# Embedding bags with a small MLP: seven groups of matmuls a half in place of eleven, and both PSUM banks of a counting step kept by one copy

## The chip, the cores and the metric

One core of one Trainium2 chip runs the kernel. The metric is the device time of one execution in microseconds, the median of several.

## The reference

There are 16 tables of 12,500 rows of 64 fp32 values, and 512 bags; a bag names 20 rows in every table. The mean of the 20 rows of each table, 16 x 64 values side by side, goes through a multilayer perceptron:

```
pooled = jax.vmap(lambda w, i: w[i].mean(axis=1), in_axes=(0, 1), out_axes=1)(emb, idx)
cat = pooled.reshape(B, -1)                 # 512 x 1024
h = jax.nn.relu(cat @ W0 + b0)              # 512 wide
h = jax.nn.relu(h @ W1 + b1)                # 256 wide
out = (h @ W2 + b2)[:, 0]
```

## The kernel before

**Two ways for the tables.** Four tables (and half of a fifth) are gathered: GpSimd issues 360 indirect DMAs of 128 rows each, 20 to a slot of `rows`, and VectorE adds up each slot (`sum_slot`, L469 to L478) when `slot_sums_in` (L100, L101) says so. GpSimd needs a slot again four slots later. The other tables, "dense", are read whole, and the bags are sums by matmul: `counts` says how often a bag names each row of a table, and the table times these counts is the sum.

**Halves.** For each of 12 dense tables `t` the bags are done in two halves `hb` of 258; in all there are 23 halves, numbered u = 2t + hb from 0 to 22 (the last table has one). A half is 98 table rows per partition, cut into seven pieces of 14. A piece's values are fp32 and are split into three bf16 terms: `hi` and `mid`, which lie side by side in `hi_mid` (weights of 128 columns), and `lo` (64 columns, two matmuls side by side in the array). So a half has 98 hi/mid matmuls (L750, `sum_hi_mid`) and 98 lo matmuls (L760, `sum_lo`), all with 258 moving columns, into one bank `ps_sum[hb]`.

**Counting.** The counts of the half that follows are made in the same stretch, in nine steps of five bag columns (the last has three), by matmuls of one-hot vectors (L716, `count`): each step writes two banks of PSUM, one for each of two row groups of the array, and there are three such pairs of banks. A burst is three steps, 30 matmuls (the third burst 26). Step s may start when the pair of step s - 3 has been copied ("kept") to `counts`, as int32 whose bytes are read as fp8 by the sums. The second bank's copy goes by VectorE (L435) except in steps 1, 4 and 7, the first bank's and those three by ScalarE (L586): 12 copies on ScalarE and 6 on VectorE, each of 490 values per partition (294 in step 8), written to every second place of `counts`.

**What else the engines do in a half.** VectorE: `rest` (L391) and `lo` (L397) of pieces, two instructions each; the one-hots of the half after next (`one_hots`, L403, 3 for h and 4 for q), which wait until all nine steps that read the old ones have been counted; slot sums; and the half's sum (`keep_sum`, L448), which waits for ScalarE's. ScalarE: `hi_mid` from `values` (L575) and from `rest` (L578), the weighing of the h one-hots (L568, `weigh`), and its part of the half's sum (L599). A piece k of the next table may be written only after lo k of the second half is done (`piece_used`), and it is needed by hi/mid k of the next first half, so all seven pieces are split in two stretches: some late in the second half and the others in the first half. SyncE loads a piece's values (L271) when the split of the piece three before it is done.

**The order.** Each engine's queue is written by hand, and this order is what the change moves: on TensorE `half` (L722 to L786), on ScalarE `first_half` and `second_half` (L622 to L653), on VectorE the loop over u (L480 to L517). TensorE starts a half only when all copies of its counts are done: `for k, steps in zip(kept, (STEPS, DVE_STEPS)): pe.wait_ge(k, (2 * t + hb + 1) * steps)`. After the last half come the layers of the perceptron in fp32 (L806 to L862), which also use the gathered bags.

## Time and profile before

| | |
|---|---|
| median of 3 runs | 542.47 us (542.33 to 542.82) |
| the profiled execution | 542.54 us |
| its span in the trace | 540.7 us |
| granted TensorE clock | 1.00 |
| TensorE busy | 519.4 us (96%), 6614 matmuls |
| VectorE busy | 463.4 us (86%) |
| ScalarE busy | 403.7 us (75%) |
| GpSimd busy | 391.6 us (72%) |

The span is what the trace covers; the metric is 1.8 us more for this execution. Busy times are shares of the whole span, and say nothing of which stage an engine is idle in. Matmuls are pipelined: one hi/mid matmul is shown with 281 ns and the next starts 0.12 us after it, so that lengths of groups are read from start to start of the groups.

### The profile page before, as it was taken

The numbers are of one execution on the slowest core, as the hardware profiler recorded it, in microseconds if no ns is written. First come the engines' busy times: TensorE is split into PE (matmuls) and PEld (weight loads), VectorE is DVE, ScalarE is ACT, GpSimd is POOL, SyncE is SP. The second block draws the span as 40 slices with busy tenths as digits, with TensorE's granted clock in tenths as the row PEclk, the third lists the DMA queues.
The fourth block names the chain that finished last, engine by engine and source line by source line (L and its number), as shares of the span: only waits on it lengthen the run. The fifth ranks groups of instructions, "written<-read, shape, count | busy, mean of one in ns | idle before, by whom it ended". The sixth has DMA issues, their size and how long they took to land.

```text
span 540.7 us, 16354 instructions
## 1 busy us (share of the span) xinstructions
PE 519.4 (96%) x6614; PEld 397.0 (73%) x6614; DVE 463.4 (86%) x698; ACT 403.7 (75%) x510; POOL 391.6 (72%) x376
## 2 busy tenths in 40 slices
PE   1689999999999999999999999999999999999998
PEld 0467777777777877777787877877778777877442
DVE  6899899999999899999899999899999889975200
ACT  5897797887778878778778778778778778772012
POOL 6777777777777777777777777777777777777200
DMA  7334424424334334334334244234234234358000
GB/s 215 94 92 129 125 61 127 128 59 126 95 92 129 94 93 125 92 93 127 88 96 125 61 115 135 62 99 145 60 96 145 71 92 130 84 136 179 13 0 0
DMA packets 28458, 54.45 MB, mean 101 GB/s; under 512 B 9603, under 2 KB 10883, under 8 KB 28420
## 3 DMA queue, kind: packets, MB, share of 16 engines
q1 hardware_dynamic: 16900, 42.11, 25.5%
q0 software_dynamic: 11520, 11.82, 11.1%
q8 instruction: 26, 0.43, 0.3%
q14 instruction: 12, 0.10, 0.1%
HBM read 53.90 MB, written 0.00 MB: 100 GB/s over the span
## 4 chain that ended last, share of the span: by engine, by line
PE 79%; DVE 14%; issue 4%; ACT 2%; DMA 1%; SPq 0%; DVEq 0%; ACTq 0%
PE ps_sum L750 42%; PE ps_sum L760 22%; PE ps_count L716 8%; PE ps_count L827 5%; DVE rest L391 3%; DVE onehot_h L403 3%; DVE counts L435 2%; DVE lo L397 2%; DVE onehot_q L403 2%; PE ps_sum L855 1%; DVE bag_rows L477 1%; ACT counts L586 1%; ACT onehot_h L607 1%; DMA idx_y<-in_r_idx 1%; PE ps_count L813 0%
## 5 line engine op out<-in xcount | busy, mean ns | idle before, releaser
L324 POOL DMA_INDIRECT rows<-in_L_rec_emb,idx_rows x360 | 388.0, 1078 | 109.7 <-issue 109.2
L750 PE MATMUL ps_sum<-counts,hi_mid 128*128 128x258 fp8e3 x2254 | 285.4, 281 | 3.6 <-ACT counts L586 2.1
L750 PEld LDWEIGHTS ps_sum<-counts,hi_mid 128*128 128x128 bf16 x2254 | 211.2, 97 | 67.3 <-issue 19.5
L586 ACT ACTIVATE counts<-ps_count 128x490 int32<-128x490 f32 (+1 forms) x276 | 159.1, 710 | 24.5 <-PE ps_count L716 24.3
L760 PE MATMUL ps_sum<-counts,lo 128*64 128x258 fp8e3 x2254 | 150.1, 281 | 0.0
L760 PEld LDWEIGHTS ps_sum<-counts,lo 128*64 128x64 bf16 x2254 | 118.5, 108 | 19.9 <-issue 11.0
L568 ACT ACTIVATE onehot_h<-onehot_h,worth 128x4312 bf16<-128x4312 bf16 x22 | 85.6, 3889 | 40.7 <-DVE onehot_h L403 40.7
L397 DVE TENSOR_TENSOR lo<-rest 128x448 bf16<-128x448 f32 x168 | 99.7, 634 | 2.9
L391 DVE TENSOR_TENSOR rest<-values 128x448 f32<-128x448 f32 x168 | 97.0, 617 | 0.7
L578 ACT ACTIVATE hi_mid<-rest 128x896 bf16<-128x896 bf16 x84 | 83.0, 988 | 17.9 <-DVE rest L391 17.9
L435 DVE CAST counts<-ps_count 128x490 int32<-128x490 f32 x138 | 82.8, 646 | 11.0 <-PE ps_count L716 10.9
L575 ACT ACTIVATE hi_mid<-values 128x896 bf16<-128x896 bf16 x84 | 82.8, 985 | 0.3
L403 DVE TENSOR_TENSOR onehot_q<-number,index_q 128x1536 bf16<-128x1536 bf16 x90 | 75.5, 896 | 0.0
L716 PE MATMUL ps_count<-onehot_h,onehot_q 60*128 60x98 bf16 x1978 | 60.5, 208 | 10.2 <-ACT onehot_h L604 3.4
L716 PEld LDWEIGHTS ps_count<-onehot_h,onehot_q 60*128 60x128 bf16 x1978 | 48.7, 95 | 26.9 <-issue 13.4
L403 DVE TENSOR_TENSOR onehot_h<-number,index_h 128x1372 bf16<-128x1372 bf16 (+2 forms) x68 | 58.7, 914 | 0.2
L477 DVE TENSOR_REDUCE bag_rows<-rows 128x64 f32<-128x1280 f32 x16 | 38.5, 2434 | 0.0
L448 DVE SCALAR_TENSOR_TENSOR dense_sum<-ps_sum,part_sum 64x258 f32<-64x258 f32 x23 | 11.6, 502 | 21.6 <-ACT part_sum L599 21.2
L670 ACT ACTIVATE hi_mid<-ps_count,bias 128x512 f32<-128x512 f32 x4 | 2.8, 688 | 27.8 <-PE ps_count L827 27.8
L827 PE MATMUL ps_count<-dense_sum,counts 128*128 128x512 f32 x48 | 21.4, 592 | 0.0
L599 ACT ACTIVATE part_sum<-ps_sum 64x258 f32<-64x258 f32 x23 | 8.8, 382 | 11.2 <-PE ps_sum L760 10.7
L827 PEld LDWEIGHTS ps_count<-dense_sum,counts 128*128 128x128 f32 x48 | 9.0, 190 | 11.0 <-issue 11.0
(43 smaller groups left out, 61.5 us busy)
## 6 DMA issues: line engine op xcount, KB each, us to landing
values<-in_L_rec_emb SPq DMA_DIRECT2D x84, 448.0 KB, 3.5
rows<-in_L_rec_emb,idx_rows POOLq DMA_INDIRECT x360
counts<-in_L_rec_W SPq DMA_DIRECT2D x2, 768.0 KB, 9.4
idx_y<-in_r_idx SPq DMA_DIRECT2D x2, 300.0 KB, 5.2
w<-in_L_rec_W SPq DMA_DIRECT2D x1, 512.0 KB
counts<-in_L_rec_W SPq DMA_DIRECT2D x1, 512.0 KB, 12.1
idx_in<-in_r_idx SPq DMA_DIRECT2D x1, 200.0 KB, 3.0
idx_y<-in_r_idx SPq DMA_DIRECT2D x2, 60.0 KB, 2.6
```

Source lines behind the costliest of these rows:

```text
L324: nc.gpsimd.indirect_dma_start(rows[:, g % SLOTS, j, :], None, emb_rows, bass.IndirectOffsetOnAxis(ap=idx_rows[:, t - TG0, n, j:j + 1].bit ...
L391: last = nc.vector.tensor_tensor(rest[:, k % 2, c], values[:, k % 3, c], values_hi[k % 3][:, c], ALU.subtract)
L397: last = nc.vector.tensor_tensor(lo[:, k, c], rest[:, k % 2, c], rest_hi[k % 2][:, c], ALU.subtract)
L403: return nc.vector.tensor_tensor(onehot[:, y0:y1, :, :], number[:, 0:n, :].rearrange("p (a n) e -> p a n e", a=1).to_broadcast([P, y1 - y0 ...
L435: nc.vector.tensor_copy(counts[hb][:, :, 2 * s * BS + 1:2 * (s * BS + n):2], count_bank(s)[1][:, 0:n * CH].rearrange("p (y h) -> p h y", h=CH)
L568: nc.scalar.activation(onehot_h[:], onehot_h[:], ACT.Copy, scale=worth[:, 0:1]).then_inc(onehot_h_weighed, 1)
L575: nc.scalar.activation(hi_mid[:, k, :, 0, :], values_hi[k % 3].rearrange("p (c d) -> p c d", d=D), ACT.Copy).then_inc(hi_made, 1)
L578: nc.scalar.activation(hi_mid[:, k, :, 1, :], rest_hi[k % 2].rearrange("p (c d) -> p c d", d=D), ACT.Copy).then_inc(mid_made, 1)
L586: last = nc.scalar.activation(counts[hb][:, :, 2 * s * BS + g:2 * (s * BS + n) - 1 + g:2], count_bank(s)[g][:, 0:n * CH].rearrange("p (y h ...
L716: last = nc.tensor.matmul(count_bank(s)[g][:, yy * CH:(yy + 1) * CH], onehot_q[64 * g:64 * g + F * J, (s * BS + yy) // 2, :, (s * BS + yy) ...
L750: nc.tensor.matmul(ps_sum[hb][:, 0:BH], hi_mid[:, k, c, :, :].rearrange("p a d -> p (a d)"), count_bytes[hb][:, k * PC + c, 0:F, :], start ...
L760: last = nc.tensor.matmul(ps_sum[hb][odd * D:(odd + 1) * D, 0:BH], lo[:, k, c * D:(c + 1) * D], count_bytes[hb][:, k * PC + c, 0:F, :], st ...
```

## The change

On TensorE, a half from half 1 on is hi/mid 0 to 3, burst, lo 0 to 3, burst, hi/mid 4 to 6, burst, lo 4 to 6. Before it was hi/mid 0-1, lo 0-1, burst, hi/mid 2-3, burst, lo 2-3, hi/mid 4, burst, lo 4, hi/mid 5-6, lo 5-6. The first half (t = 0, hb = 0) keeps eleven groups, with hi/mid 4 and lo 4 moved ahead of the third burst and lo 2-3 ahead of the second. A step's two banks are one PSUM tensor now and are kept by one copy, by ScalarE in steps 0, 2, 3, 4, 5, 6, 8 and by VectorE in steps 1 and 7. The splits of pieces, the bursts of copies, `find_qh`, the one-hots and slot sums stand at other places of the queues of VectorE and ScalarE.

```diff
-    ACT_STEPS = (1, 4, 7)
-    DVE_STEPS = STEPS - len(ACT_STEPS)
+    KEEPS = ((0, 2, 3, 4, 5, 6, 8), (1, 7))
...
-        return [g for g in range(NG) if min(2 * max(0, -(-(33 * g - 5) // 50)), NH) == u]
+        return [g for g in range(NG) if min(max(1, -(-(67 * g + 20) // 50)), NH) == u]
...
-        ps_count = [[psum(f"ps_count{k}_{g}") for g in range(2)] for k in range(BANKS)]
+        ps_pair = [ctx.enter_context(nc.psum_tensor(f"ps_count{k}", [P, 1024], F32)) for k in range(BANKS)]
+        ps_count = [[pair[:, 512 * g:512 * g + 512] for g in range(2)] for pair in ps_pair]
...
+        def pair_kept(hb, s):
+            n = min(BS, Y - s * BS)
+            return (counts[hb][:, :, 2 * s * BS:2 * (s * BS + n)].rearrange("p h (y g) -> p h y g", g=2),
+                    ps_pair[s % BANKS][:].rearrange("p (g c) -> p g c", g=2)[:, :, 0:n * CH]
+                    .rearrange("p g (y h) -> p h y g", h=CH))
...
@@ VectorE, keep
-                if s in ACT_STEPS:
+                if s not in KEEPS[1]:
                     return
-                nc.vector.tensor_copy(counts[hb][:, :, 2 * s * BS + 1:2 * (s * BS + n):2],
-                                      count_bank(s)[1][:, 0:n * CH].rearrange("p (y h) -> p h y", h=CH)
-                                      ).then_inc(kept[1], 1)
+                dst, src = pair_kept(hb, s)
+                nc.vector.tensor_copy(dst, src).then_inc(kept[1], 1)
...
@@ VectorE, the loop over u
+                if u == 0:
+                    split(0, 3)
+                    keep_burst(0)
+                    for k in (4, 5):
+                        split(0, k)
+                    keep_burst(1)
+                    split(0, 6)
+                elif hb == 0:
+                    split(t, 4)
+                    keep_burst(0)
+                    for k in (5, 6):
+                        split(t, k)
+                    keep_burst(1)
+                    for g in slot_sums_in(u):
+                        sum_slot(g)
+                else:
+                    for g in slot_sums_in(u):
+                        sum_slot(g)
+                    keep_burst(0)
+                    for k in (0, 1):
+                        if counting:
+                            split(t + 1, k)
+                    keep_burst(1)
+                    for k in (2, 3):
+                        if counting:
+                            split(t + 1, k)
+                if (t, hb) in ((1, 0), (2, 0)):
+                    find_qh(t)
                 keep_burst(2)
...
@@ ScalarE, first_half (t > 0) and second_half
+                    split(t, 4)
+                    if second_next:
+                        keep_burst(t, 1, 0)
+                    split(t, 5)
+                    split(t, 6)
+                    if second_next:
+                        keep_burst(t, 1, 1)
...
                     keep_burst(t + 1, 0, 0)
                     split(t + 1, 0)
+                    split(t + 1, 1)
                     keep_burst(t + 1, 0, 1)
-                    split(t + 1, 1)
+                    split(t + 1, 2)
                     keep_burst(t + 1, 0, 2)
-                    split(t + 1, 2)
+                    split(t + 1, 3)
...
@@ TensorE, half
+                    for k in range(4):
+                        sum_hi_mid(k)
+                    count_burst(0)
+                    for k in range(4):
+                        sum_lo(k)
+                    if part is not None:
+                        turn_indices(part)
+                    count_burst(1)
+                    for k in range(4, NP):
+                        sum_hi_mid(k)
+                    count_burst(2)
+                    for k in range(4, NP):
+                        sum_lo(k)
```

How instructions moved, at three places. First TensorE in the last half (u = 22), which has no counting; `ps_sum<-counts,hi_mid` are the hi/mid matmuls and `ps_sum<-counts,lo` the lo ones. Before:

```order
L750 MATMUL ps_sum<-counts,hi_mid 128x258 x28
L760 MATMUL ps_sum<-counts,lo 64x258 x28
L750 MATMUL ps_sum<-counts,hi_mid 128x258 x28
L760 MATMUL ps_sum<-counts,lo 64x258 x28
L750 MATMUL ps_sum<-counts,hi_mid 128x258 x14
L760 MATMUL ps_sum<-counts,lo 64x258 x14
L750 MATMUL ps_sum<-counts,hi_mid 128x258 x28
L760 MATMUL ps_sum<-counts,lo 64x258 x28
```

And of the change, the last half but one (seven rows) and the last (four):

```order
L773 MATMUL ps_sum<-counts,hi_mid 128x258 x56
L739 MATMUL ps_count<-onehot_h,onehot_q 128x98 x30
L783 MATMUL ps_sum<-counts,lo 64x258 x56
L739 MATMUL ps_count<-onehot_h,onehot_q 128x98 x30
L773 MATMUL ps_sum<-counts,hi_mid 128x258 x42
L739 MATMUL ps_count<-onehot_h,onehot_q 128x98 x26
L783 MATMUL ps_sum<-counts,lo 64x258 x42
L773 MATMUL ps_sum<-counts,hi_mid 128x258 x56
L783 MATMUL ps_sum<-counts,lo 64x258 x56
L773 MATMUL ps_sum<-counts,hi_mid 128x258 x42
L783 MATMUL ps_sum<-counts,lo 64x258 x42
```

Eight groups became four, and in a half with counts eleven became seven; the number of matmuls is the same.

Second, ScalarE in a second half (u = 3), from its first copy of counts to the half's sum. `counts<-ps_count_0` and `_1` are copies of the first and second bank, `hi_mid<-values` and `hi_mid<-rest` the two copies of a piece, `onehot_h<-onehot_h,worth` the weighing. Before:

```order
L586 ACTIVATE counts<-ps_count_0 128x98x5 x2
L586 ACTIVATE counts<-ps_count_1 128x98x5
L586 ACTIVATE counts<-ps_count_0 128x98x5
L575 ACTIVATE hi_mid<-values 128x14x64
L578 ACTIVATE hi_mid<-rest 128x14x64
L586 ACTIVATE counts<-ps_count_0 128x98x5 x2
L586 ACTIVATE counts<-ps_count_1 128x98x5
L586 ACTIVATE counts<-ps_count_0 128x98x5
L575 ACTIVATE hi_mid<-values 128x14x64
L578 ACTIVATE hi_mid<-rest 128x14x64
```

Now:

```order
L602 ACTIVATE counts<-ps_count 128x98x10 x2
L590 ACTIVATE hi_mid<-values 128x14x64
L593 ACTIVATE hi_mid<-rest 128x14x64
L590 ACTIVATE hi_mid<-values 128x14x64
L593 ACTIVATE hi_mid<-rest 128x14x64
L602 ACTIVATE counts<-ps_count 128x98x10 x3
L590 ACTIVATE hi_mid<-values 128x14x64
L593 ACTIVATE hi_mid<-rest 128x14x64
L602 ACTIVATE counts<-ps_count 128x98x10
L602 ACTIVATE counts<-ps_count 128x98x6
```

Four short copies of a burst became two or three long ones, and a second piece stands ahead of the second burst; one more piece (3) follows the rows shown, ahead of the weighing.

Third, VectorE in a first half (u = 2). `counts<-ps_count_1` is a copy of the second bank, `rest<-values` and `lo<-rest` are a piece, `bag_rows<-rows` a slot sum. Before:

```order
L391 TENSOR_TENSOR rest<-values 128x448 x2
L397 TENSOR_TENSOR lo<-rest 128x448 x2
L435 CAST counts<-ps_count_1 128x98x5 x2
L391 TENSOR_TENSOR rest<-values 128x448 x2
L397 TENSOR_TENSOR lo<-rest 128x448 x2
L435 CAST counts<-ps_count_1 128x98x5 x2
L391 TENSOR_TENSOR rest<-values 128x448 x2
L397 TENSOR_TENSOR lo<-rest 128x448 x2
L391 TENSOR_TENSOR rest<-values 128x448 x2
L397 TENSOR_TENSOR lo<-rest 128x448 x2
L435 CAST counts<-ps_count_1 128x98x5
L435 CAST counts<-ps_count_1 128x98x3
```

Now:

```order
L399 TENSOR_TENSOR rest<-values 128x448 x2
L405 TENSOR_TENSOR lo<-rest 128x448 x2
L443 CAST counts<-ps_count 128x98x10
L399 TENSOR_TENSOR rest<-values 128x448 x2
L405 TENSOR_TENSOR lo<-rest 128x448 x2
L399 TENSOR_TENSOR rest<-values 128x448 x2
L405 TENSOR_TENSOR lo<-rest 128x448 x2
L483 TENSOR_REDUCE bag_rows<-rows 128x64
```

A first half splits three pieces (4, 5, 6) in place of four, has one copy ahead of piece 5 and one at its end, and a slot sum goes ahead of the third burst's copy and the one-hots.

## Rows read from the trace of the kernel before

**Rows 1.** Windows, 60:480: PE, PEld, DVE, ACT, POOL busy us (instructions); clock, DMA share, GB/s
```profile
60.00:480.00 420.00, 419.07 (x5722) 332.18 (x5718) 395.16 (x593) 343.12 (x432) 327.08 (x305) 1.00 0.37 102
```

**Rows 2.** Timeline of TensorE, one half: start us, us, engine, line, operation, count
```profile
208.01 3.50 PE L750 MATMUL ps_sum<-counts,hi_mid 128*128 128x258 fp8e3 x28
211.44 1.84 PE L760 MATMUL ps_sum<-counts,lo 128*64 128x258 fp8e3 x28
213.21 3.50 PE L750 MATMUL ps_sum<-counts,hi_mid 128*128 128x258 fp8e3 x28
...
222.64 0.86 PE L716 MATMUL ps_count<-onehot_h,onehot_q 60*128 60x98 bf16 x30
223.43 1.84 PE L760 MATMUL ps_sum<-counts,lo 128*64 128x258 fp8e3 x28
225.21 1.84 PE L750 MATMUL ps_sum<-counts,hi_mid 128*128 128x258 fp8e3 x14
226.98 0.78 PE L716 MATMUL ps_count<-onehot_h,onehot_q 60*128 60x98 bf16 x26
227.68 1.01 PE L760 MATMUL ps_sum<-counts,lo 128*64 128x258 fp8e3 x14
228.63 3.50 PE L750 MATMUL ps_sum<-counts,hi_mid 128*128 128x258 fp8e3 x28
```

**Rows 3.** Groups by line and shape: busy us, mean ns of one; idle before
```profile
L324 POOL DMA_INDIRECT rows<-in_L_rec_emb,idx_rows x360 | 388.0, 1078 | 109.7 <-issue 109.2 <-DVE bag_rows L477 0.3 <-POOL idx_rows L315 0.2
...
L586 ACT ACTIVATE counts<-ps_count 128x490 int32<-128x490 f32 x253 | 150.4, 720 | 24.5 <-PE ps_count L716 24.3
...
L568 ACT ACTIVATE onehot_h<-onehot_h,worth 128x4312 bf16<-128x4312 bf16 x22 | 85.6, 3889 | 40.7 <-DVE onehot_h L403 40.7
...
L586 ACT ACTIVATE counts<-ps_count 128x294 int32<-128x294 f32 x23 | 13.8, 598 | 0.0
```

**Rows 4.** Timeline of ScalarE: four copies of counts, then a piece
```profile
244.13 2.39 ACT L586 ACTIVATE counts<-ps_count 128x490 int32<-128x490 f32 x4
246.31 1.00 ACT L575 ACTIVATE hi_mid<-values 128x896 bf16<-128x896 bf16 x1
247.14 1.00 ACT L578 ACTIVATE hi_mid<-rest 128x896 bf16<-128x896 bf16 x1
```

**Rows 5.** Timeline of VectorE: a piece, two copies, one-hots, slot sum, half's sum
```profile
238.14 1.16 DVE L391 TENSOR_TENSOR rest<-values 128x448 f32<-128x448 f32 x2
...
240.46 1.23 DVE L435 CAST counts<-ps_count 128x490 int32<-128x490 f32 x2
...
250.69 2.52 DVE L403 TENSOR_TENSOR onehot_h<-number,index_h 128x1568 bf16<-128x1568 bf16 x3
...
256.33 2.42 DVE L477 TENSOR_REDUCE bag_rows<-rows 128x64 f32<-128x1280 f32 x1
258.78 0.49 DVE L448 SCALAR_TENSOR_TENSOR dense_sum<-ps_sum,part_sum 64x258 f32<-64x258 f32 x1
```

**Rows 6.** Timeline of the tail: last gather, last slot sum, bank kept, split bags, first gathered layer
```profile
503.96 0.95 POOL L324 DMA_INDIRECT rows<-in_L_rec_emb,idx_rows  x1 [0.30 <-issue]
...
506.45 2.35 DVE L477 TENSOR_REDUCE split_rows<-rows 128x64 f32<-128x1280 f32 x1 [5.98 <-DMA rows<-in_L_rec_emb,idx_rows]
...
508.71 0.68 DVE L521 TENSOR_SCALAR gathered_sum<-ps_count 128x512 f32<-128x512 f32 x1
...
518.58 0.65 PE L822 MATMUL ps_sum<-identity,split_rows 128*64 128x128 f32 x4
...
519.16 3.70 PE L827 MATMUL ps_count<-gathered_sum,counts 128*128 128x512 f32 x8
```

**Rows 7.** Timelines, first half: VectorE's splits 2, 3 begin; TensorE's third burst, hi/mid 5, 6
```profile
28.08 1.15 DVE L391 TENSOR_TENSOR rest<-values 128x448 f32<-128x448 f32 x2
...
38.76 0.78 PE L716 MATMUL ps_count<-onehot_h,onehot_q 60*128 60x98 bf16 x26
...
40.44 3.50 PE L750 MATMUL ps_sum<-counts,hi_mid 128*128 128x258 fp8e3 x28
```

More of the change, by code:

```diff
@@ L581, in keep @@
             def keep(t, hb, s):
-                n = min(BS, Y - s * BS)
+                if s not in KEEPS[0]:
+                    return
                 act.wait_ge(counted, (2 * t + hb) * STEPS + s + 1)
-                for g in range(2 if s in ACT_STEPS else 1):
-                    last = nc.scalar.activation(counts[hb][:, :, 2 * s * BS + g:2 * (s * BS + n) - 1 + g:2],
-                                                count_bank(s)[g][:, 0:n * CH].rearrange("p (y h) -> p h y", h=CH),
-                                                ACT.Copy)
-                last.then_inc(kept[0], 1)
+                dst, src = pair_kept(hb, s)
+                nc.scalar.activation(dst, src, ACT.Copy).then_inc(kept[0], 1)
             def keep_sum(t, hb):
@@ L710, in count @@
                 if s >= BANKS:
-                    pe.wait_ge(kept[0], (2 * t + hb) * STEPS + s - BANKS + 1)
-                    pe.wait_ge(kept[1], (2 * t + hb) * DVE_STEPS + s - BANKS + 1 - sum(x <= s - BANKS for x in ACT_STEPS))
+                    for k, steps in zip(kept, KEEPS):
+                        before = sum(x <= s - BANKS for x in steps)
+                        if before or hb or not isinstance(t, int) or t > 0:
+                            pe.wait_ge(k, (2 * t + hb) * len(steps) + before)
                 for yy in range(n):
@@ L722, in half @@
             def half(t, hb, following, part=None):
[L729 to L730 removed]
+                for k, steps in zip(kept, KEEPS):
+                    pe.wait_ge(k, (2 * t + hb + 1) * len(steps))
                     pe.sem_inc(pe_gate, 1)
```

83 lines of the change are left out of this document (31 added, 52 removed).

## The prediction

> **What bounds the kernel now.** I read the busy time first. In the 420 us from 60 to 480 us TensorE is busy 419.1, VectorE 395.2, ScalarE 343.1 [rows 1]: TensorE has no idle time to give, so only less work or cheaper work on it can shorten this stretch. The timeline of TensorE shows what a half is made of: 28, 28, 28, 28, 14, 14 ... matmuls of two kinds with three bursts of counts between, and one half follows the other after 228.63 - 208.01 = 20.62 us [rows 2]. The tail is a second regime, of fp32 layers that begin when the last half is done; beside it GpSimd still issues gathers, until 504 [rows 6].
>
> The same rows price a border between two kinds. From its start to the next group's start, a hi/mid group takes 3.43 us with 28 matmuls (208.01 to 211.44) and 1.77 with 14 (225.21 to 226.98). So 14 matmuls cost 1.66 and the rest, 0.11, is the border. For lo it is 1.77 with 28 (211.44 to 213.21) and 0.95 with 14 (227.68 to 228.63): 0.82 and 0.13 [rows 2]. One hi/mid-to-lo border and one back cost 0.24 us; unrounded starts could make it 0.22.
>
> **Part 1, fewer groups on TensorE.** Seven groups instead of eleven: the number of matmuls, of borders to and from counts (H to C 2, C to L 2, L to C and C to H 1) stays, two borders H to L and two L to H go. That is 2 x 0.23 = 0.46 us a half. The order holds for halves 1 to 22, the last (without counts) going from eight groups to four, again two pairs; the very first half keeps eleven. 22 x 0.46 = **10.1 us less**. Ends: 22 x 0.44 = 9.7 and 22 x 0.48 = 10.6. All of it lies on the path, since nothing else ends there. A half is then 20.16 us: hi/mid to 6.75, counts to 7.54, lo to 10.97, counts to 11.77, hi/mid to 16.86, counts to 17.56, lo to 20.16.
>
> **Part 2, the copies out of PSUM.** Before, ScalarE makes 12 copies of 490 values a half (the last shorter), VectorE 6; four on ScalarE take 244.13 to 246.31, 0.545 each [rows 4], while a single one lasts 720 ns and one of 294 values 598 [rows 3]. Now a copy moves 980 values. No row shows a copy that takes its values by turns from two banks. Its price between starts is at least 0.545 + 490 x 0.62 ns = 0.85 us (slope of 294 to 490 [rows 3]) and, as the nearest upper end, 2 x 0.545 = 1.09. I take **0.96**, by the slope of the longest copy, 3889 ns for 4312 values against some 830 between starts for 896 [rows 3, 4], 0.85 to 0.90 ns a value, for the engine and not the place sets that. The Trainium skill, page ScalarE: Activation LUTs, section "Step-by-step: what each stage is for", puts every function at 0.833 ns an element; by it the pair would be 0.95, and no stall below would differ. On VectorE two copies last 1.23 together, the row at 240.46 [rows 5]; a pair I put at 1.05, between half of that, if the count of instructions were all, and 1.23. Per half ScalarE spends on copies what it did (12 x 0.545 = 6.5 before, 7 pairs of which the last is short, 6.4, now), VectorE 2.1 us in place of 3.6. None of that is on the path by itself.
>
> **Part 3, what the new order makes wait.** A piece's split takes VectorE 2.32 us (238.14 to 240.46), its one-hots 5.64 (250.69 to 256.33), of which the h part 2.5 [rows 5]; ScalarE needs two copies of about 0.83 per piece and 3.9 for the weighing [rows 3, 4]; a slot sum is 2.4 [rows 6]. I walk one pair of halves with these, times from the start of each half.
> - Second half (VectorE's last copy of the half before done at 18.5 of that half): one-hots h done at 0.9, weighing to 4.8, the half's sum, a step on ScalarE and then one on VectorE of 0.49 [rows 5], at 5.8, slot sum to 8.2, copy of step 1 to 9.2, splits 0 to 3 to 18.5, copy of step 7 to 19.5. ScalarE: steps 0, 2 to 9.1, pieces 0 and 1 (each held by VectorE's rest) to 13.5, steps 3 to 5 to 16.4, piece 2 to 18.1, steps 6, 8 to 19.85. The next half needs all copies at 20.16: **0.3 us to spare**.
> - First half: weighing ends 5.85, piece 4 to 8.9, steps 0, 2 to 10.75, pieces 5, 6 to 14.5, steps 3 to 5 to 17.4, landed 17.55. TensorE wants the bank of step 5 for step 8 at 17.3: **0.3 us late**. What is queued behind it on TensorE is step 8, lo 4 to 6 and the next half. ScalarE's weighing waits for VectorE's one-hots, not for that.
> Where the second half has no slot sum (five of its eleven), VectorE is 0.8 earlier and nothing is late. Six late ones at 0.1 to 0.3 make **1.0 us** (0 to 3).
>
> **Part 4, the first half.** Its eleven groups stay, but the third burst comes after lo 4 and the copies of steps 3 to 5 come behind piece 5 on ScalarE. Third burst before: 38.76 [rows 7]. VectorE's splits 2 and 3 begin at 28.08 before [rows 7], and now 0.4 later, as the prologue's copy of step 7 waits for longer ones: 28.5 + 3 x 2.32 + 1.05 = 36.5 for splits 2 to 4 and a copy, and piece 5's rest at 37.7; ScalarE's mid 5 ends 38.6, and steps 3 to 5 follow to 41.5. The burst is over at 41.9 where it and lo 4 were over at 40.4 before [rows 7]. **1.4 us more** (0.5 to 2). The prologue itself is hidden behind the weighing of half 1.
>
> **Sum.** -10.1 + 1.0 + 1.4 = -7.7 against the profiled 542.54 (span 540.7 and 1.8 around it, and 0.07 above the median 542.47, which I ignore): **534.8**. The granted clock is 1.00 [rows 1] and TensorE gets no longer rests, so no term for it. The weights of the first layer are loaded when half 21 is over, as before; relative to TensorE nothing moves.
>
> **Rivals.**
> - *The gathers end it.* They are paced by GpSimd, not TensorE: last issue 503.96, its sum done 506.45 + 2.35 = 508.8; then the split bags are turned (0.58, 518.58 to 519.16) and a bank is kept (0.68), and the first gathered layer may start at 509.5, where it started at 519.16 [rows 6]. So no more than 9.65 us can be gained. If no stall of part 3 occurs and part 4 is small, this is the end: 532.9. For: TensorE is 9 us earlier, GpSimd issues the same 360. A gather takes 1078 ns in the mean [rows 3] and 0.95 at the end, beside an idle VectorE [rows 6]. The Trainium skill, SBUF: State Buffer, "Who interferes with whom", says a VectorE operation on the shared port shuts GpSimd out; by that rule the gathers would not come sooner, as the same one-hots are made. Against: it needs every slack of part 3. Chance 0.18.
> - *The reordered queues stall more than I walk.* With 0.3 us to spare, a quarter us a half is easily lost: 22 x 0.25 = 5.5 in place of 1.0: 539.3. For: VectorE is now behind in both halves. Chance 0.22.
> - *Pairs cost as much as two singles*, 1.09: five on the chain to step 8 add 0.65, VectorE's 0.14, so 1.1 us late in six pairs of halves and 0.25 in five, 7.9; with 0.5 more in the first half 10.1 - 1.9 - 7.9 = 0.3 less: 542.2. Chance 0.05.
> - *Reading two banks by turns is slow, and ScalarE becomes the bound*: slower. Place: ScalarE's copies of steps 0, 2 to 5 ahead of step 8. It decides from 1.1 us a pair. At 1.3 the chain is 0.3 + 5 x 0.34 + 0.4 = 2.4 late in six pairs of halves, 1.5 in five, 22: about 557. For: no row has such a read. Against: copies already read every 98th value. Chance 0.10.
> - *The borders stay*, because waits at pieces of 14 cost and not the change of kind: nothing gained, 542.5 + 2.4 = 544.9. Against: a group of 28 has such a wait inside and costs no 0.11 for it [rows 2]. Chance 0.03.
>
> **Numbers.** Forecast 0.42, its own range 533.5 to 537. Range for 8 in 10: 532.5 (gathers) to 541.0 (the stalls), leaving out some 0.17. A measurement tells 0.2% (1.1 us) from no change. Faster 0.82, within 0.05, slower 0.13.
>
> **What would show it.** A half of 20.16 us in TensorE's timeline with hi/mid groups of 56 in 6.75 us; a copy of 980 at 1.13 to 1.2 us long, 0.96 between starts; the split bags turned near 510.9 in place of 518.58; short idle of TensorE ahead of counts, by ScalarE's copies, in halves after a slot sum; the split bags' sum again at 506 to 509. It is wrong if halves stay over 20.4, if the copies of pairs last over 1.3, or if TensorE waits in the tail for VectorE's last sum.

## The result, and the profile after

| | before | changed |
|---|---|---|
| median | 542.64 us (542.33 to 542.95) | 539.14 us (538.30 to 540.17, 4 runs) |
| the profiled execution, its span | 542.54, 540.7 | 538.30, 536.5 |
| granted TensorE clock | 1.00 | 1.00 |
| VectorE, ScalarE, GpSimd busy | 463.4, 403.7, 391.6 | 437.0, 393.7, 397.1 |

The ratio is 0.9936, 95% interval 0.9924 to 0.9948: 3.5 us faster, where 7.7 were forecast. In the profiled execution it is 4.2 us, and what follows is reckoned in that one.

The half first. TensorE's timeline in the changed kernel, one half and the first group of the next (columns: start us, us, engine, line, operation, count):

```profile
169.85 6.82 PE L773 MATMUL ps_sum<-counts,hi_mid 128*128 128x258 fp8e3 x56
176.60 0.87 PE L739 MATMUL ps_count<-onehot_h,onehot_q 60*128 60x98 bf16 x30
177.41 3.49 PE L783 MATMUL ps_sum<-counts,lo 128*64 128x258 fp8e3 x56
180.82 0.86 PE L739 MATMUL ps_count<-onehot_h,onehot_q 60*128 60x98 bf16 x30
181.62 5.16 PE L773 MATMUL ps_sum<-counts,hi_mid 128*128 128x258 fp8e3 x42
186.71 0.78 PE L739 MATMUL ps_count<-onehot_h,onehot_q 60*128 60x98 bf16 x26
187.42 2.67 PE L783 MATMUL ps_sum<-counts,lo 128*64 128x258 fp8e3 x42
190.02 6.82 PE L773 MATMUL ps_sum<-counts,hi_mid 128*128 128x258 fp8e3 x56
```

From start to start 56 hi/mid take 6.75, 56 lo 3.41, 42 hi/mid 5.09, and the half 190.02 - 169.85 = 20.17 us, where it took 20.62 [rows 2]. The gathers and the copies, as groups by line and shape (busy us, mean ns of one, then the idle time before them):

```profile
L332 POOL DMA_INDIRECT rows<-in_L_rec_emb,idx_rows x360 | 393.5, 1093 | 109.6 <-issue 109.4 <-POOL idx_rows L323 0.2
...
L602 ACT ACTIVATE counts<-ps_count 128x980 int32<-128x980 f32 x138 | 129.8, 997 | 26.0 <-PE ps_count L739 25.4
...
L443 DVE CAST counts<-ps_count 128x980 int32<-128x980 f32 x46 | 53.9, 1172 | 18.4 <-PE ps_count L739 18.4
```

A copy of a pair lasts 997 ns on ScalarE and 1172 on VectorE. The first row matters most: the same 360 gathers take 1093 ns in the mean, not 1078 [rows 3], 5.5 us in all. The tail shows what that does; its timeline, with what ended the idle time before a row in brackets:

```profile
492.81 1.16 PE L850 MATMUL ps_count<-identity,bag_rows 128*128 128x128 f32 x8
...
509.53 0.94 POOL L332 DMA_INDIRECT rows<-in_L_rec_emb,idx_rows  x1 [0.31 <-issue]
510.98 1.05 PE L850 MATMUL ps_count<-identity,bag_rows 128*128 128x128 f32 x8
511.90 2.29 DVE L483 TENSOR_REDUCE split_rows<-rows 128x64 f32<-128x1280 f32 x1 [18.07 <-DMA rows<-in_L_rec_emb,idx_rows]
511.96 0.43 PE L859 MATMUL ps_sum<-identity,split_rows 128*64 128x128 f32 x2
514.12 1.28 DVE L536 TENSOR_SCALAR gathered_sum<-ps_count 128x512 f32<-128x512 f32 x2
514.25 0.43 PE L859 MATMUL ps_sum<-identity,split_rows 128*64 128x128 f32 x2 [1.86 <-DVE split_rows L483]
514.95 3.67 PE L864 MATMUL ps_count<-gathered_sum,counts 128*128 128x512 f32 x8 [0.26 <-DVE gathered_sum L536]
```

TensorE is at the first matmuls of the tail that turn bags (L850) at 492.81. Before:

```profile
499.44 1.16 PE L813 MATMUL ps_count<-identity,bag_rows 128*128 128x128 f32 x8
```

So 6.6 us of gain have arrived there. The last gather ends at 510.5, before at 504.9 [rows 6]. TensorE then waits for the last slot's sum, and the first gathered layer begins 519.16 - 514.95 = 4.2 us earlier: 2.4 us are lost in the tail. The prediction's gathers rival gave the slack of this place as 9.65 us; TensorE 6.6 us earlier and the gathers 5.6 us later make 12.2, 2.5 more than that. The chain that ended last has changed its engine; before it was TensorE by 79%:

```profile
POOL 73%; issue 20%; PE 4%; DMA 1%; DVE 1%; SPq 0%; POOLq 0%; ACT 0%
```

The gathers cost time on the path at a second place, at 460 us (VectorE, a gather, and TensorE's next half):

```profile
460.55 2.52 DVE L483 TENSOR_REDUCE bag_rows<-rows 128x64 f32<-128x1280 f32 x1 [1.99 <-DMA rows<-in_L_rec_emb,idx_rows]
...
461.78 0.94 POOL L332 DMA_INDIRECT rows<-in_L_rec_emb,idx_rows  x1 [0.30 <-issue]
...
473.33 1.17 DVE L443 CAST counts<-ps_count 128x980 int32<-128x980 f32 x1
...
474.97 1.22 PE L773 MATMUL ps_sum<-counts,hi_mid 128*128 128x258 fp8e3 x9 [0.83 <-DVE counts L443]
```

VectorE waits 1.99 us for the rows of a slot, its splits and copies behind that are late, and TensorE waits for the last copy. That half (u = 21) takes 22.25 us, 2.1 more than its neighbours.

The bill of the profiled execution: 22 halves 0.44 shorter, 9.7 less; the first half 25.24 (21.45 to 46.69) in place of 23.78, 1.5 more; half 21, 2.1 more; other stalls of halves, net of those before, about 0 (before, halves 2, 4, 5 and 6 cost 2.7 over 20.61; now the same four cost 2.1 over 20.17, and halves 9, 13 and 17 0.15 each); the prologue 0.4 less; the tail 2.4 more. Together 4.1 less, where the profiled execution is 4.2 less.

### The profile page after: what moved, and what is told of

Same layout as the page of the kernel before. It is cut to its first block, busy times and chain, and to the rows that moved or that the text cites. A ratio compares the mean times of both kernels' runs of the same rounds, so it can differ in the third digit from the quotient of the medians.

```text
span 536.5 us, 16100 instructions
## 1 busy us (share of the span) xinstructions
PE 511.0 (95%) x6614; PEld 405.9 (76%) x6614; DVE 437.0 (81%) x606; ACT 393.7 (73%) x395; POOL 397.1 (74%) x376
## 4 chain that ended last, share of the span: by engine, by line
POOL 73%; issue 20%; PE 4%; DMA 1%; DVE 1%; SPq 0%; POOLq 0%; ACT 0%
POOL rows L332 73%; PE ps_count L864 2%; PE ps_sum L892 1%; DMA idx_in<-in_r_idx 1%; DMA rows<-in_L_rec_emb,idx_rows 0%; DVE split_rows L483 0%; POOL idx_rows L323 0%; PE ps_count L898 0%; SPq L263 0%; POOLq L103 0%; ACT y L696 0%; DVE gathered_sum L536 0%; POOLq L330 0%
## 5 line engine op out<-in xcount | busy, mean ns | idle before, releaser
L332 POOL DMA_INDIRECT rows<-in_L_rec_emb,idx_rows x360 | 393.5, 1093 | 109.6 <-issue 109.4
L773 PE MATMUL ps_sum<-counts,hi_mid 128*128 128x258 fp8e3 x2254 | 277.7, 281 | 4.4 <-DVE counts L443 1.6
L773 PEld LDWEIGHTS ps_sum<-counts,hi_mid 128*128 128x128 bf16 x2254 | 215.2, 97 | 60.3 <-issue 10.2
L602 ACT ACTIVATE counts<-ps_count 128x980 int32<-128x980 f32 (+1 forms) x161 | 142.6, 951 | 26.0 <-PE ps_count L739 25.4
L783 PE MATMUL ps_sum<-counts,lo 128*64 128x258 fp8e3 x2254 | 142.1, 280 | 0.0
L783 PEld LDWEIGHTS ps_sum<-counts,lo 128*64 128x64 bf16 x2254 | 123.1, 108 | 10.3 <-issue 1.4
L405 DVE TENSOR_TENSOR lo<-rest 128x448 bf16<-128x448 f32 x168 | 99.8, 634 | 2.9
L593 ACT ACTIVATE hi_mid<-rest 128x896 bf16<-128x896 bf16 x84 | 80.2, 955 | 24.9 <-DVE rest L399 24.9
L399 DVE TENSOR_TENSOR rest<-values 128x448 f32<-128x448 f32 x168 | 97.4, 619 | 0.5
L590 ACT ACTIVATE hi_mid<-values 128x896 bf16<-128x896 bf16 x84 | 79.8, 950 | 0.3
L443 DVE CAST counts<-ps_count 128x980 int32<-128x980 f32 x46 | 53.9, 1172 | 18.4 <-PE ps_count L739 18.4
L483 DVE TENSOR_REDUCE split_rows<-rows 128x64 f32<-128x1280 f32 x2 | 4.7, 2365 | 24.4 <-DMA rows<-in_L_rec_emb,idx_rows 24.4
L864 PE MATMUL ps_count<-dense_sum,counts 128*128 128x512 f32 x48 | 21.4, 592 | 0.0
```

Source lines behind the costliest of these rows:

```text
L332: nc.gpsimd.indirect_dma_start(rows[:, g % SLOTS, j, :], None, emb_rows, bass.IndirectOffsetOnAxis(ap=idx_rows[:, t - TG0, n, j:j + 1].bit ...
L399: last = nc.vector.tensor_tensor(rest[:, k % 2, c], values[:, k % 3, c], values_hi[k % 3][:, c], ALU.subtract)
L405: last = nc.vector.tensor_tensor(lo[:, k, c], rest[:, k % 2, c], rest_hi[k % 2][:, c], ALU.subtract)
L443: nc.vector.tensor_copy(dst, src).then_inc(kept[1], 1)
L590: nc.scalar.activation(hi_mid[:, k, :, 0, :], values_hi[k % 3].rearrange("p (c d) -> p c d", d=D), ACT.Copy).then_inc(hi_made, 1)
L593: nc.scalar.activation(hi_mid[:, k, :, 1, :], rest_hi[k % 2].rearrange("p (c d) -> p c d", d=D), ACT.Copy).then_inc(mid_made, 1)
```

## Experiments

The question was where the gathers get their 5.6 us from, and whether that is all that is missing. Ratios are to the kernel before, measured beside each run on the same chip.

**Are the gathers on the path?** Three kernels that leave ten gathers out (of the last slot, in the first one):

```diff
-                for j in range(J):
+                for j in range(J - 10 if g == 17 else J):
```

> The changed kernel with 10 of the 360 gathers left out, those of the last slot (so 10 rows a bag of half a table are not summed). Theory A (the gathers end the changed kernel): gathers end some 12.5 us sooner than its 510.5, TensorE no longer waits ahead of the split bags and the first gathered layer, so 2.4 us less, about 536.0 us; the wait of VectorE for a slot in half 21 (2 us) stays. Theory B (waits in the queues took the missing gain, the gathers only fill the gap): within 0.5 us of the changed kernel, 538.3 to 540.2.

Measured 536.37 us, 0.9885 [0.9868, 0.9901]. Without ten of the last slot's the gathers end at 498.0, no wait for them is left in the tail, and 2.8 us are back (2.4 in the profiled execution). Half 21 stays at 22.19.

The same with g == 4, so that all slots behind the fifth come earlier:

> The changed kernel with 10 gathers left out of slot sum 4 (an early one), so that all later slots land 12.5 to 14 us sooner. Theory A: both the wait in the tail (2.4 us) and the wait of half 21 for a slot (2.1 us) go: about 534.0 us, which is also what the prediction's sum gave without the gathers. Theory B: no more than 1 us less than the changed kernel, 537.5 to 539.

Measured 534.36 us, 0.9842 [0.9826, 0.9859]. Half 21 now takes 20.17 and TensorE is at the tail at 491.21. The second loss too is the gathers'.

And the kernel before with ten fewer at g == 4:

> The kernel before with the same 10 gathers left out. Both theories: no change, 542.6 us, since its gathers ended 8 us ahead of their use. If it got faster by over 1 us, fewer gathers would help by another way than the end they set (DMA traffic, VectorE's port), and e2 would not speak for theory A.

Measured 542.81 us, 0.9998 [0.9988, 1.0007]. There the gathers end at 491.5, 13 us earlier, and nothing comes of it: before the change they were not on the path.

**Which part of the change slows the gathers?** First TensorE's eleven groups put back into the changed kernel (`half`: hi/mid 0-1, lo 0-1, burst, and so on as before), all other queues as changed:

> The changed kernel with TensorE's half put back to eleven groups, the queues of ScalarE and VectorE and the copies of two banks kept. If borders between hi/mid and lo cost 0.45 us a half: halves of 20.6 us in place of 20.17, the table stage 10 us longer, TensorE ends later than the gathers, about 543 to 545 us. If borders were not what was saved (rival: the paired copies or the queues gave the 4 us): within 1 us of the changed kernel, 538 to 540.

Measured 547.94 us, 1.0094 [1.0077, 1.0111]: slower than expected. From half 7 on, every other half takes 20.6 and those between 21.1 to 21.2, with this in them:

```profile
209.01 0.31 PE L739 MATMUL ps_count<-onehot_h,onehot_q 60*128 60x98 bf16 x6 [0.37 <-ACT counts L602]
```

The bursts come at other times than the copies are queued for. The gathers end at 510.7, as in the changed kernel, but one of them is unlike all others of that kernel:

```profile
376.88 2.53 DVE L411 TENSOR_TENSOR onehot_h<-number,index_h 128x1568 bf16<-128x1568 bf16 x3
377.24 6.21 POOL L332 DMA_INDIRECT rows<-in_L_rec_emb,idx_rows  x1 [0.30 <-issue]
379.33 3.29 DVE L411 TENSOR_TENSOR onehot_q<-number,index_q 128x1536 bf16<-128x1536 bf16 x4
```

It lasts until 0.82 us after the last of seven one-hot operations, 4.8 us longer than it would behind the first alone. Without it the gathers would end near 506, by estimate. So this run does not clear TensorE's order: with the old one, the other 359 take 1077 ns in the mean.

Then single copies in the new order:

```diff
-    KEEPS = ((0, 2, 3, 4, 5, 6, 8), (1, 7))
+    ACT_STEPS = (1, 4, 7)
+    KEEPS = (tuple(range(9)), (0, 2, 3, 5, 6, 8))
```

> The changed kernel's seven groups and queues, but each bank copied by itself as before (12 copies on ScalarE, 6 on VectorE, of 490 values). Theory C (VectorE's fewer and longer copies are what the gathers lose by): VectorE works 2.4 us more a pair of halves, and 305 gathers start from 60 to 480 us as before, in place of 299; the gathers end at 505, and if ScalarE and VectorE keep up the time is 534 to 536. Theory D (the order of pieces and one-hots on VectorE is what they lose by): 299 gathers again, end at 510, 538 us or more. Beside either, TensorE may wait for the copies: in this order VectorE has 2.4 us less slack a pair of halves, and halves over 20.3 us would show that the pairs are what makes seven groups possible.

Measured 549.53 us (547.37 to 556.58), 1.0122 [1.0076, 1.0168]. The second halves with a slot sum (5, 9, 13, 17, 21) take 21.9 to 22.4, since TensorE waits for VectorE's copies. Seven groups in this order need the pairs: they are what frees VectorE for it. The gathers end at 519.4, with 294 in the 420 us from 60 to 480 us; but two of them (at 173.78 and 297.31) are again of the long kind, 6.03 us each, 4.8 over what the first operation explains. Without these 9.6 us the end would be near 510, as in the changed kernel: by this estimate single copies in the new queues make the gathers neither slower nor faster.

And pair copies alone, with the old order of all queues and eleven groups:

> The other part alone: copies of two banks with the queues and the eleven groups of the kernel before. No border goes, so 542.6 us or more; with 0.3 us more latency of a copy, TensorE may wait ahead of some bursts (0.1 to 0.5 a half: 542.6 to 550). Theory C: 299 gathers from 60 to 480 us. Theory D: 305.

Measured 542.37 us, 0.9991 [0.9981, 1.0001]. No time is won, TensorE is as before (halves of 20.61), and the last gather begins at 508.69, not 503.96. Two things make these 4.7 us: the first gather begins at 10.89 and not at 7.40, as its indices are ready later in this execution, and the gathers last 1082 ns in the mean and not 1078. Counted from the 101st gather on, the rest take 354.8 us before, 359.3 here and 362.2 in the changed kernel. A part of the delay comes with the pairs, unseen, as the gathers are not on the path here. From 60 to 480 us 305 gathers run before, 302 here, 300 in the changed kernel: this lies between the two theories, and decides for neither.

**Is one border 0.11 us?** Only the first merge undone (hi/mid 0-1, lo 0-1, hi/mid 2-3, burst, lo 2-3):

> The changed kernel with one of the two merges undone on TensorE: hi/mid 0-1, lo 0-1, hi/mid 2-3, burst, lo 2-3, burst, hi/mid 4-6, burst, lo 4-6; all else kept. One more border each way: halves of 20.39 to 20.41 us in place of 20.17, the table stage 4.9 us longer, which TensorE feels in full while the gathers still end at 510: the split bags turned at 516 to 517 without a wait, 540.5 to 541.5 us. If borders cost nothing and only the place of bursts counts: 538.3 to 540.2.

Measured 548.67 us, 1.0107 [1.009, 1.0124]. Every other half takes 20.38, 0.21 over 20.17, as one pair of borders should. The total missed, for the halves between take 21.4:

```profile
236.56 1.70 PE L773 MATMUL ps_sum<-counts,hi_mid 128*128 128x258 fp8e3 x13 [0.91 <-DVE counts L443]
```

By the groups' lengths the first burst comes 8.6 us into a half and not 6.75. VectorE's copy of step 1 waits for it with four splits queued behind. The gathers end at 507.5, 3.0 us ahead of the changed kernel's, though only TensorE's queue was altered.

**What the tail can take.** Gathered layer and split bags moved behind other work of TensorE, and VectorE keeps its bank ahead of the last slot's sum:

```diff
-            if XB > 0:
-                turn_split_bags()
...
+            turn_split_bags()
+
+            pe.wait_ge(bags_kept, 2)
+            for m in range(M0):
+                first_layer(m, w0_gathered[:, 1, :], gathered_sum[:, 1, :], False, False)
```

> The changed kernel with another tail: the bank of bags of half the gathered tables is kept ahead of the last slot's sum, and TensorE turns the split bags after the first gathered layer (3.4 us) instead of before it. Theory A: the gathers still end at 510.5 and their sum at 514.2, but TensorE works meanwhile; of the 2.4 us lost in the tail nearly all come back, 536.0 to 536.5 us. If something else held the tail: no change, 538.3 to 540.2.

Measured 536.17 us, 0.9876 [0.9859, 0.9892]; the gathers end at 510.8 as ever, and the tail's loss is back. With half 21's slot sum put behind pieces 0 and 1 and both gathered layers ahead of the split bags as well:

> The changed kernel with three edits against the gathers' end: both gathered layers run ahead of the split bags (6.9 us of TensorE's work beside the last slot's gathers and sum), VectorE keeps both banks of bags ahead of the last slot's sum, and in half 21 the slot sum stands behind pieces 0 and 1 instead of ahead of the first burst's copy. Theory A: half 21 takes 20.2 us in place of 22.2, nothing waits in the tail, and 4.3 us come back: 534.0 to 534.6 us, what e2 gave with 10 gathers left out. If half 21's wait only moves: 536.

Measured 535.96 us, 0.9873 [0.9856, 0.9889], a miss. Half 21 is still 21.77:

```profile
474.59 1.58 PE L776 MATMUL ps_sum<-counts,hi_mid 128*128 128x258 fp8e3 x12 [1.53 <-DVE counts L443]
```

VectorE no longer waits for rows, yet what stands ahead of its last copy is more than the half holds. The tail in this order takes 0.6 us more than in the run before, with a wait of TensorE for VectorE's last bank. Then the slot sum was put behind the last copy:

```diff
                 keep_burst(2)
+                if u == 21:
+                    for g in slot_sums_in(u):
+                        sum_slot(g)
```

> The changed kernel with both gathered layers of the tail ahead of the split bags, VectorE keeping both banks of bags ahead of the last slot's sum (as in e9), and the slot sum of half 21 put behind the third burst's copy in place of behind pieces 0 and 1. Theory A (the rest of half 21's loss is VectorE's queue): half 21 takes 20.2 us in place of 21.8 in e9 and 22.25 in the changed kernel, TensorE comes to the tail at about 490.8, nothing there waits for gathers, and the time is 534.0 to 534.8 us. Theory B (what is left is the gathered rows themselves): the copy waits again, half 21 stays near 21.8 and the time is 535.8 to 536.3 us.

Measured 534.73 us, 0.9853 [0.9837, 0.987]. Half 21 takes 20.17, TensorE is at the tail at 491.06. The rest of that half's loss was VectorE's queue. (The tail is that of the run before.)

**The first half.** On top of the kernel of 535.96, ScalarE's copies of steps 3 to 5 ahead of piece 5:

```diff
                     split(0, 4)
-                    split(0, 5)
                     keep_burst(0, 1, 1)
+                    split(0, 5)
```

> As e9_tail_and_sum, and in the first half ScalarE copies steps 3 to 5 ahead of piece 5 instead of behind it. If the prediction's part 4 is right (these copies make the first half 1.4 us longer): the first half falls from 25.2 to 23.8 us, TensorE is 1.0 to 1.4 us earlier in all that follows, and the time is 533.0 to 533.5 us. If the first half is held by something else: the time of e9.

Measured 535.95 us, 0.9872 [0.9856, 0.9888]: nothing. The third burst waits less, and hi/mid 5 waits for its piece (0.75 us, at 41.82). The place of the copies only decides which wait shows; that VectorE's pace at the pieces is the bound agrees with the run of one operand below, whose first half is 23.83 us with shorter `lo` instructions.

**What makes a gather long?** In the changed kernel one of 1.61 us comes back about every second half, as at 269.81, where the kernel before (second fence) has 0.95:

```profile
268.55 1.17 DVE L443 CAST counts<-ps_count 128x980 int32<-128x980 f32 x1
268.56 0.94 POOL L332 DMA_INDIRECT rows<-in_L_rec_emb,idx_rows  x1 [0.30 <-issue]
...
269.64 2.53 DVE L411 TENSOR_TENSOR onehot_h<-number,index_h 128x1568 bf16<-128x1568 bf16 x3
269.81 1.61 POOL L332 DMA_INDIRECT rows<-in_L_rec_emb,idx_rows  x1 [0.30 <-issue]
```

```profile
271.88 2.59 DVE L403 TENSOR_TENSOR onehot_h<-number,index_h 128x1568 bf16<-128x1568 bf16 x3
271.90 0.95 POOL L324 DMA_INDIRECT rows<-in_L_rec_emb,idx_rows  x1 [0.30 <-issue]
```

Beside a copy out of PSUM 0.94; 0.17 us into a one-hot operation 1.61; 0.02 us after its start 0.95. Two edits of VectorE's instructions ask whether their length or their operands count. `rest` and `lo` in three instructions of 300 values in place of two of 448:

> The changed kernel with a piece's rest and lo each made by three instructions of 300 or 296 values in place of two of 448. Theory P (a gather that begins while VectorE runs an operation with two operands in SBUF waits for its end): such an operation is 0.45 us long in place of 0.6, the gather's wait behind it falls by a quarter (of 20 us in splits 4 or 5), gathers end near 506, and the time is 536 to 537, if VectorE's 1.4 us more a pair of halves stays hidden. Theory Q (a gather's length comes from its DMAs or from GpSimd itself): the gathers end at 510 again, 538.3 to 540.2 or more.

Measured 538.67 us, 0.9922 [0.9905, 0.9938]. The gathers end at 502.7, 8 us earlier, but halves 1 to 20 take 0.2 us more in the mean (VectorE has more instructions), and TensorE is at the tail only at 495.63: one bound exchanged for the other, and the time expected (536 to 537) is missed.

`lo` made from `rest` by a copy with one operand (the subtraction is left out):

> The changed kernel with lo made by a copy of rest (one operand in SBUF) in place of rest minus its high half (two operands); lo is then rest itself, the subtraction is left out. Theory P (gathers wait for VectorE's operations with two operands in SBUF): the gathers that begin beside lo last 0.95 us as beside an idle VectorE, the mean from 60 to 480 us falls from 1100 to some 1060 ns, gathers end near 500 to 503, time 536.0 or less. Theory Q (any work of VectorE lengthens them, by its length): mean and end as in the changed kernel unless the copies are shorter.

Measured 534.05 us, 0.9834 [0.9816, 0.9851]. An instruction takes 408 ns and not 634, so this is not only another operand. From half 5 on all halves are 20.17 but one of 20.34, the first is 23.83, and TensorE is at the tail at 487.85; there it loses 4.6 us, as the gathers end at 505.9 and not by 503. The operand is not what counts: 34 gathers that begin with 0.20 us of such a copy left take 1.02 us, again 0.82 plus the remainder. A copy with one operand from SBUF to SBUF holds a gather too, where one out of PSUM does not.

Now the other direction, `rest` and `lo` in one instruction of 896 values:

```diff
-    PIECE_CUTS = (slice(0, PC * D // 2), slice(PC * D // 2, PC * D))
+    PIECE_CUTS = (slice(0, PC * D),)
```

> The changed kernel with the rest and the lo of a piece each made by one VectorE instruction of 896 values in place of two of 448: the other direction. Theory P: the mean of the gathers' starts from 60 to 480 us rises from 1100 to 1120 to 1150 ns, they end between 517 and 525 us and, ending later than TensorE, set the end: 545 to 553 us. Theory Q: 1100 ns, gathers end near 510 us, 538 to 540 us.

Measured 583.93 us, 1.0756 [1.0738, 1.0774], far over both expectations: fewer instructions for the same work, and 45 us more than the changed kernel. Timeline:

```profile
230.25 1.08 DVE L399 TENSOR_TENSOR rest<-values 128x896 f32<-128x896 f32 x1
230.83 1.32 POOL L332 DMA_INDIRECT rows<-in_L_rec_emb,idx_rows  x1 [0.30 <-issue]
...
232.38 1.08 DVE L399 TENSOR_TENSOR rest<-values 128x896 f32<-128x896 f32 x1
232.46 1.82 POOL L332 DMA_INDIRECT rows<-in_L_rec_emb,idx_rows  x1 [0.30 <-issue]
...
233.50 1.09 DVE L405 TENSOR_TENSOR lo<-rest 128x896 bf16<-128x896 f32 x1
...
234.51 1.08 DVE L399 TENSOR_TENSOR rest<-values 128x896 f32<-128x896 f32 x1
234.58 1.82 POOL L332 DMA_INDIRECT rows<-in_L_rec_emb,idx_rows  x1 [0.30 <-issue]
```

These rows give the rule. At 232.46 `rest` has 1.00 us to run and the gather takes 1.82; at 230.83 it has 0.50 to run and the gather takes 1.32. In both it is 0.82 plus what is left of the operation under way. The `lo` behind it does not hold the gather again. Over all nineteen traces, 2982 gathers begin 0.04 us or more into a two-operand operation of VectorE; all but 25 last 0.82 plus the remainder (at least 0.94) to within 0.03 us. Of these 25, nineteen are the first gather of a run, 0.22 us longer, and three are the long ones above. A delayed gather ends 0.82 us after that operation's end, the next begins 0.30 later, 1.12 in all: just inside the next `rest`, as the pitch of two operations is 2.13. So the 73 gathers that begin in a `rest` take 1.72 us in the mean, near the worst case, where the changed kernel's 82 take 1.19. What the gathers lose comes back to VectorE: it waits 51.5 us for rows of slots in nine waits, and TensorE for VectorE's copies. The granted clock is 0.97 from 60 to 480 us here, where it was 1.00, and how much of the 45 us is the clock's was not separated.

Fine one-hots on f1, h in 4 instructions and q in 7 in place of 3 and 4:

```diff
-    H_PIECES, Q_PIECES = (0, 8, 15, 22), (0, 6, 11, 17, 22)
+    H_PIECES, Q_PIECES = (0, 6, 12, 17, 22), (0, 3, 6, 9, 12, 15, 18, 22)
```

> f1 with VectorE's one-hots cut finer: the h of a half in 4 instructions in place of 3 and the q in 7 in place of 4, same elements in all. Theory P (a gather waits for VectorE's operation beside it to end, so its length counts): the mean of the gathers' starts from 60 to 480 us falls from 1100 to about 1080 ns or less and they end near 505 us; the time is that of f1 within 0.5 us, or up to 3 us more if the extra instructions (about 0.5 us a half on VectorE) make TensorE wait. Theory Q (the length of a gather's start has to do with its own DMAs or GpSimd alone): the mean stays at 1100 and they end near 510 us.

Measured 535.15 us, 0.9861 [0.9844, 0.9877]. Mean of the 360 gathers 1063 ns, the last over at 500.4, against 1089 and 511.8 in f1 (whose first gather began 2.2 us later). The time is f1's, as TensorE is the bound in both.

**Is that all that was missing?** The changed kernel, with no other edit than cuts chosen by the rule:

```diff
-    H_PIECES, Q_PIECES = (0, 8, 15, 22), (0, 6, 11, 17, 22)
+    H_PIECES, Q_PIECES = (0, 6, 12, 17, 22), (0, 4, 8, 12, 17, 22)
```

> The changed kernel with nothing else altered than the cuts of the one-hots: the h of a half in 4 instructions (6, 6, 5, 5 columns) in place of 3, the q in 5 (4, 4, 4, 5, 5) in place of 4. Rule read from the traces (timelines of f2, f3 and the changed kernel): a gather that begins while a two-operand operation of VectorE has r us still to run takes 0.82 + r us (0.94 at least), does not wait for the operation after it, and takes 0.94 beside a copy or a slot sum. With the next gather 0.30 us later, h and q of such lengths cost 0.37 us a half in waits by that rule, those of the changed kernel 1.39 and those of f2, though cut finer, 0.63. So the mean of the gathers' starts falls to 1060 ns or less (f2 had 1064), they end at 500 us or earlier, half 21 waits for no rows and takes 20.2 to 20.4, no wait for gathers is left in the tail, and the time is 533.8 to 535.3 us. The rival (the late end of the gathers is not what the changed kernel lacks, as the tail or half 21 have other waits behind): 536 to 538.5 us.

Measured 534.8 us (534.06 to 535.27), 0.9854 [0.9837, 0.987]. Its group of gathers, its chain, and its tail:

```profile
L332 POOL DMA_INDIRECT rows<-in_L_rec_emb,idx_rows x360 | 383.9, 1066 | 109.6 <-issue 109.1
```

```profile
PE 90%; DVE 5%; ACT 2%; issue 2%; DMA 0%; SPq 0%; DVEq 0%
```

```profile
490.96 1.16 PE L850 MATMUL ps_count<-identity,bag_rows 128*128 128x128 f32 x8
...
502.70 0.94 POOL L332 DMA_INDIRECT rows<-in_L_rec_emb,idx_rows  x1 [0.30 <-issue]
505.19 2.34 DVE L483 TENSOR_REDUCE split_rows<-rows 128x64 f32<-128x1280 f32 x1 [13.20 <-DMA rows<-in_L_rec_emb,idx_rows]
...
509.12 1.05 PE L850 MATMUL ps_count<-identity,bag_rows 128*128 128x128 f32 x8
510.10 0.65 PE L859 MATMUL ps_sum<-identity,split_rows 128*64 128x128 f32 x4
510.21 0.69 DVE L536 TENSOR_SCALAR gathered_sum<-ps_count 128x512 f32<-128x512 f32 x1 [2.09 <-PE ps_count L850]
510.69 3.70 PE L864 MATMUL ps_count<-gathered_sum,counts 128*128 128x512 f32 x8
```

Half 21 takes 20.26, VectorE's last sum is over before TensorE asks for it, and TensorE is the chain again. Half of the expectation missed: the gathers end at 503.6 and not by 500. Their first began at 10.36 us in this execution (7.55 in the changed kernel, 8.30 in f2); from the 101st on they take 353.2 us, as in f2, where the changed kernel's take 362.2. The forecast by the rule that five q instructions would serve better than seven did not come true either. The rule holds for a single gather; the sum over a half also hangs on the moment in which its first one meets the one-hots, which the forecast had averaged.

> f1 with the one-hots of g1. If the gathers were all that f1's moved sums and layers made up for, nothing is left for them to gain here: the time is that of g1 and f1 within 0.5 us (533.8 to 535.0). If the two add up (another wait of f1 goes with the quicker gathers), 533.5 or less.

Measured 535.38 us, 0.986 [0.9844, 0.9877]. This is f1 with the one-hots of g1, 0.4 us over the range expected. The two gains do not add up; g1, g2, f1 and f2 differ by no more than their intervals. All four beat the changed kernel and the one before, and g1 with the smallest edit.

## Why the prediction was half right

- **Part 1, the borders: right.** 20.16 us a half were worked out, 20.17 measured, 9.7 us in all for 22 halves at 0.44, the lower end given. The hi/mid groups of 56 take the forecast 6.75. Undoing one merge costs 0.21 in the halves that wait for nothing else. The Trainium skill, TensorEngine Tiling (Array Packing), section "Key Properties", says that changing the tiling mode drains TensorE; that the border is where 128 columns change to two times 64 agrees, with 0.21 to 0.22 us for one change and back; no run here shows what is drained.
- **Part 2, the copies: close.** ScalarE's pair is 0.88 us between starts in the first half (two from 32.71, the next operation at 34.47) against 0.96 taken and 0.85 as the lower bound; its length 997 ns, under the 1.13 to 1.2 named. So a pair is far under two singles (1.09), and the rival of slow reads by turns is gone; no run copies 980 values out of one bank, so that the turns cost nothing is not shown. VectorE's is 1.09 against 1.05.
- **Part 3, the stalls: near in size, wrong in place, one cause absent.** The walk had 0.3 us to spare at the end of a second half and was 0.3 late in the first half, ahead of step 8. In halves 7 to 20 TensorE waits nowhere ahead of counts: with 0.88 us a pair, ScalarE is through step 5 17.2 us into half 10, not 17.4. What is lost is 0.15 us at the end of each of halves 9, 13 and 17, where VectorE's last copy ends 19.7 us into the half (forecast 19.5): 0.5 in all against 1.0, and 0.6 less than before in halves 2 to 6, which the sum had not in it. And the walk took a slot's rows as landed whenever VectorE comes to add them. In half 21 they were not, by 1.99 us, and it lost 2.1.
- **Part 4, the first half: right in size**, 1.5 against 1.4. The mechanism was told too narrowly: with the copies moved, another wait of the same size takes over.
- **The step that failed: the gathers' end.** The sum left it out, and the rival that had it took "last issue 503.96" over from the trace of before, with the words that "GpSimd issues the same 360". GpSimd does, but a gather waits for what VectorE has under way, and VectorE's queue was rewritten. Their end moved from 504.9 to 510.5. That cost 2.4 us in the tail and 2.1 in half 21, together 4.5; the forecast of the profiled execution was 534.8, the execution took 538.3. The other terms together came out 1.0 better than the sum had them. In the run that alters only the one-hots' cuts (534.8) the two losses are gone, and so they are with ten gathers fewer (534.36), while the kernel before gains nothing by those ten: the gathers' end is shown to be the cause. That 534.8 is the forecast to the tenth is luck.
- **A rule half applied.** The prediction cites the Trainium skill, SBUF — State Buffer, "Who interferes with whom", for gathers that would not come sooner. The same section says that a VectorE instruction with two SBUF inputs contends with a GpSimd instruction that reads SBUF, that the order of issue decides who blocks, and that on trn2 `tensor_reduce` never contends. The rows agree: 0.82 us plus the remainder of the two-operand operation under way, and 0.94 at 461.78 in the middle of a slot sum. They also fit the order: a gather that begins within 0.03 us of an operation's start takes 0.94 to 0.95, and then VectorE's `lo` takes 671 ns in the mean in place of 621. Since the wait depends on the moment, "the same one-hots are made" was no argument for the same sum of waits, and it looked at one-hots alone: what the gathers last over 0.94 us is, by the operation that each began in, 15.4 us in `rest`, 15.3 in h and 17.1 in q before, and 19.9, 16.9 and 16.9 in the changed kernel.

What stays open: why just the new order meets more long waits than the old. The share in `rest` is 15.6 us with the pairs alone in the old queues, and 19.8 to 20.1 in the kernels with the new queues of VectorE, also with TensorE's eleven groups; with nine groups it is 17.6. That points to VectorE's order, and to the pitch of its operations against the 1.12 us of a delayed gather and the 1.25 of an undelayed one, but no run puts back VectorE's queue alone. Why three gathers waited for a whole run of one-hots, 6.0 to 6.2 us, and all others for one operation, is open too.

## What to carry to other kernels

An engine that is off the critical path has a length of its own that the change can move. Before taking its end over from the old trace, look at what its instructions wait for inside their own duration, here from 0.94 to 1.82 us with no idle time shown, and ask whether the edit moves that. When gathers by GpSimd run beside VectorE, keep its operations from SBUF to SBUF short and look at their pitch: the cuts of one-hots were worth 4 us here, the kernel with uncut pieces took 45 more. When a large part of a gain is missing, take work out of the suspected chain first (ten gathers less), and out of the old kernel too: the pair of runs tells what the path is. And before an end time of two runs is compared, look for single long instructions and a late first one: each moved the gathers' end here by as much as the effect sought.

## What was not expected of the hardware

- A GpSimd gather takes 0.94 us alone and 0.82 plus the remainder of a VectorE operation under way, if that is a two-operand one (seen up to 1.85 us from 60 to 480 us) or a copy from SBUF to SBUF (1.02). Beside copies out of PSUM and slot sums it takes 0.94 to 0.95. It waits for one operation, but three of some 6800 waited for all that were left of seven one-hots in a row.
- The effect is not monotone in the work: with 84 instructions of 896 values each in place of 168 of 448, both `rest` and `lo` take less time on VectorE, 91.1 and 91.7 us against 97.4 and 99.8, and the kernel is 8% slower (with the granted clock at 0.97 from 60 to 480 us, where it was 1.00).
- A ScalarE copy of 980 values out of two banks lasts 997 ns, where one of 490 out of one bank lasted 720 [rows 3].
